# Filler products of TensorE taken out ahead of the cross scores and of the ranking in a decoder layer

## The chip, the cores and the metric

One core of one Trainium2 chip runs the whole layer in one launch. The metric is device time in microseconds of that launch. The engines are PE (TensorE: products, with its weight loads shown as PEld), DVE (VectorE), ACT (ScalarE), POOL (GpSimd) and SP (SyncE, which here only issues DMAs). They run side by side, each through its own list of instructions in order, and wait for each other on semaphores.

## The reference

The layer takes x (8 batches of 256 rows, 256 features) and a context of the same shape. It is post-norm and has three parts:

```
x = layernorm(x + self_attention(x))            # 16 heads of 16, causal, queries times a gate
x = layernorm(x + cross_attention(x, ctx, ctx)) # 16 heads of 16, masked keys, biases
x = layernorm(x + experts(x))                   # 8 experts, 256 -> 1024 -> 256, each row to its best 2
```

The experts' part has a router ahead of it: softmax(x @ Wr), the two largest of eight values of each row, and their weights scaled to a sum of 1.

## The kernel before

The program has two stages, one after the other: `attention` (both attentions and the router, some 580 us) and `experts` (the rest). The change lies in `attention`.

`attention` works by batches of 256 rows. There is a stream A for self attention and a stream C for cross attention. A stream turns rows into queries, keys and values (`features`, L645 to L650, and `values`), and then handles 16 heads. Queries and keys are each split into three bf16 parts; DMAs on SP's queue stack these parts along the partitions, six copies for the queries (`bring_q`, L438) and six for the keys, so that one product of bf16 operands has the precision of f32. A head has its scores computed twice: `scores_for_max` (L684 for C, L688 and L689 for A) writes them to the bank `pm`, from which DVE reads each row's largest value (L1114, L1117); when all 16 heads are through, DVE splits the maxima, PE transposes them (L702), ACT copies them (L970), a DMA adds them as further rows to the stacked queries (L443), and `scores` (L715, L719, L720) computes the scores again with the maximum subtracted. ACT takes the exponential (L959), and `weigh_four` (L735) multiplies by the values, four heads at a time.

The order of the work on each engine is written out by hand. `iteration(i, odd)` runs for i from 0 to 9 and has two loops over 21 steps s. In the first, PE computes the scores for the maxima of A, batch i, along with the scores of C, batch i-2, and works on the end of A's batch i-1: context keys, output product, then at s = 11 and 12 the transposed rows and the cross queries of batch i-1. In the second loop, PE computes the scores for the maxima of C, batch i-1, along with the scores of A, batch i; it ends C's batch i-2 and prepares A's batch i+1. The router of batch i-2 is spread over the second loop: the transposed rows at s = 12, `logits` at s = 13, and `places` at the last step. `places` ranks the rows that chose an expert: from the table `chosen`, which DVE writes (L1244), it computes with a triangle of ones how many rows stand ahead of each (L780, L781, L783); DVE makes slots of that (L1251 to L1262), and POOL scatters the rows to memory (L627).

`fill` (L661 to L665) is a helper that issues `count` products of 128 x 128 by 128 in bf16 from two constant tables, into a bank whose content nobody reads. It is called in three places of `attention`:

- in `scores_for_max`, at head 0 of a cross batch: 40 products into `pm`, after the wait for `max_read` and ahead of the waits for the stacked queries, the stacked keys and the mask rows. There are eight cross batches.
- in `places`, for all batches but the last: 24 products into `C.pp`, after the wait for `nm_evac` and ahead of the wait for `chosen_ready`. That makes seven rankings.
- at the end of the stage: 150 products, while the experts' stage is being prepared.

Five products each stand at two places at the very start, written out.

Of the kernel before, what the change touches and what calls it, by code (L numbers as in the profile page):

```python
# [14 lines left out]
P = 128  # L15
# [47 lines left out]
LAG = 5  # L63
WLAG = 2
FILL_FIRST = 5
FILL_QUERIES = 40
FILL_PLACES = 24
FILL_END = 150
FILL_START = 0
FOUR = 4  # L70
# [20 lines left out]
def wait(eng, sem, value):  # L91

    if value <= 0:
        return
    eng.wait_ge(sem, value)
# [190 lines left out]
def attention(nc, ctx, R, x, ctx_in, mask, w_q1, w_k1, w_v1, w_o1, gate_raw, wqT, bq, wkT, bk, wvT, bv,  # L286
# [10 lines left out]
    C = Stream(nc, ctx, R, "cross", True)  # L297
# [46 lines left out]
    pm = ctx.enter_context(nc.psum_tensor("pm", [P, 2, 512], F32))  # L344
# [64 lines left out]
    def has(i, shift):  # L409

        return 0 <= i + shift < B
# [222 lines left out]
    def _(pe):  # L634
# [27 lines left out]
        def fill(bank, count):  # L662

            for _ in range(count):
                pe.matmul(bank, identb[:], tri_qk[:], start=True, stop=True)  # L665

        def scores_for_max(T, b, par, h):

            if h == 0:
                wait(pe, max_read, T.head(b, h) - 1)  # L670
                if T.cross:
                    fill(pm[:, 0, 0:P], FILL_QUERIES)
                if T.cross and b == 0:
                    pe.wait_ge(const_ready, 2)
                wait(pe, T.q_stacked, 16 * PLACES * (b + 1))
                wait(pe, T.k_stacked, 16 * PLACES * (b + 1))
                if T.cross:
                    wait(pe, mask_stacked, 16 * (b + 1))
            wait(pe, max_read, T.head(b, h) - 1)
            q, k = T.qs[0:T.max_k, par, h], T.ks[0:T.max_k, par, h]  # L680
            bank = pm[:, h % 2]
            if T.cross:
                for t in range(TT):
                    last = pe.matmul(bank[:, t * S:(t + 1) * S], q[:, t * P:(t + 1) * P], k, start=True, stop=True)  # L684
            else:
                for t, o in ((0, 0), (1, P)):
                    n = (t + 1) * P
                    pe.matmul(bank[:, o:o + n], q[:, t * P:(t + 1) * P], k[:, 0:n], start=True, stop=False)  # L688
                    last = pe.matmul(bank[:, o + n - P:o + n], identb[:], tri_qk[:], start=False, stop=True)  # L689
            last.then_inc(max_full, 1)  # L690
# [82 lines left out]
        def places(b):  # L773

            if has(b, 1):
                wait(pe, C.nm_evac, b + 2)
                fill(C.pp[:, 0:P], FILL_PLACES)
            wait(pe, chosen_ready, b + 1)
            rows = chosen[:].rearrange("p t e -> p (t e)")
            pe.matmul(C.pp[:, 0:TT * E], upper[:], rows, start=True, stop=False)  # L780
            pe.matmul(C.pp[:, E:TT * E], all_ones[:], chosen[:, 0], start=False, stop=True)  # L781
            for t in range(TT):
                last = pe.matmul(C.pp[:, TT * E:(TT + 1) * E], all_ones[:], chosen[:, t],  # L783
                                 start=(t == 0), stop=(t == TT - 1))
            last.then_inc(places_full, 1)
# [57 lines left out]
        def iteration(i, odd):  # L843
            for s in range(H + LAG):
                if has(i, 0) and s < H:
                    scores_for_max(A, i, odd, s)
# [28 lines left out]
            for s in range(H + LAG):  # L875
                if has(i, -1) and s < H:
                    scores_for_max(C, i - 1, 1 - odd, s)
                if has(i, 0) and s >= LAG:
                    scores(A, i, odd, s - LAG)
                    if s >= LAG + WLAG and (s - LAG - WLAG) % FOUR == FOUR - 1:  # L880
                        weigh_four(A, i, (s - LAG - WLAG) // FOUR)
                if has(i, -1) and s == H + 1:
                    transpose_max(C, i - 1)
                if has(i, -2):
                    if s == WEIGHTED[1] and not has(i, -1):
                        wait(pe, places_read, i - 2)
                    end(C, i - 2, s, *((C.q_evac, i) if has(i, -1) else (C.nm_evac, i - 1)))
                if has(i, 1) and i > 0:
                    prepare(i + 1, s)
                if has(i, -1) and s == VALUES[1]:  # L890
                    if has(i, -2):
                        values(C, i - 1, C.res_done, i - 1)
                    else:
                        values(C, i - 1, C.q_evac, i)
                if has(i, -2) and s == X2_T:

                    wait(pe, C.ln_done, i - 1)
                    if has(i, -1):
                        wait(pe, C.v_evac, i)
                    transpose(C, x2[:, (i - 2) * TT:(i - 1) * TT], x2T_full)  # L900
                if has(i, -2) and s == LOGITS:
                    logits(i - 2)
                if has(i, -2) and s == H + LAG - 1:
                    places(i - 2)
# [1005 lines left out]
```

## Time and profile before

| | |
|---|---|
| three runs, median (lowest to highest) | 865.07 us (861.67 to 869.39) |
| profiled execution | 867.78 us |
| its span, first to last instruction | 866.0 us |
| its mean granted clock of PE | 0.907 |
| busy: PE, DVE, ACT, POOL | 675.4, 597.8, 363.3, 154.6 us |

The profiled execution is one run with the hardware profiler on. Times in its rows are microseconds from the first instruction. A row of a time line has the start, the time from the first start to the last end of a merged run of like instructions, the engine, the line of the kernel, the operation, what it writes and reads, its shape and how many there are; in brackets is how long the engine was idle before it and what released it. The granted clock is the share of TensorE's full clock of 2.4 GHz that was granted; it has two levels, 1.00 (2.4 GHz) and 0.50 (1.2 GHz), and a mean in between says that a stretch holds both.

### The profile page before, as it was taken

To read this page: it belongs to the slowest core of one execution; us is meant where nothing else is said; L and a number is where in the kernel's file an instruction comes from. 1 tells how busy PE (TensorE), PEld (TensorE's weight loads), DVE (VectorE), ACT (ScalarE), POOL (GpSimd) and SP (SyncE) were. 2 spreads that over 40 slices of the span, in tenths; PEclk is the share of its full clock that TensorE was granted. 3 is DMA by queue.
4 is the path that set the end of the run, shared out by engine and by line. 5 is a ranking of instruction groups with operands and counts; after the bars stand their busy time and mean duration, and the time that the engine had idled before them with its cause. 6 is when DMAs were issued, how large, how long until landed. Compare 5 with 4: busy or idle time off the path is not lost. (4 is left out here: it accounts for less than half of the span.)

```text
span 866.0 us, 16548 instructions
## 1 busy us (share of the span) xinstructions
PE 675.4 (78%) x6344; PEld 531.8 (61%) x6344; DVE 597.8 (69%) x1275; ACT 363.3 (42%) x624; POOL 154.6 (18%) x180
## 2 busy tenths in 40 slices
PE   4259678888988988889888777667999999999500
PEld 3236556665765765667656544266888999999500
DVE  3554576676776866867767537266999999988354
ACT  1014144345344434443454431405656666665213
POOL 2312022222240241132210401110000000000472
PEclk9578899999999999999999986877999999999855
DMA  4655965766749656657662430527978897786243
GB/s 134 85 121 129 141 79 99 131 117 90 125 97 149 78 115 116 80 127 128 117 82 62 120 47 2 171 79 270 337 233 267 277 326 258 279 273 206 86 127 110
DMA packets 100519, 127.14 MB, mean 147 GB/s; under 512 B 7608, under 2 KB 90072, under 8 KB 100440
## 3 DMA queue, kind: packets, MB, share of 16 engines
q1 hardware_dynamic: 80632, 95.01, 49.4%
q10 hardware_dynamic: 16736, 22.68, 8.7%
q0 software_dynamic: 3072, 8.39, 3.0%
q8 instruction: 50, 0.82, 0.5%
q14 instruction: 29, 0.24, 0.1%
HBM read 84.49 MB, written 16.00 MB: 116 GB/s over the span
## 5 line engine op out<-in xcount | busy, mean ns | idle before, releaser
L959 ACT ACTIVATE p<-ps 128x384 f32<-128x384 f32 (+1 forms) x256 | 131.9, 543 | 96.9 <-PE ps L715 48.1
L1114 DVE TENSOR_REDUCE cross_mx<-pm 128x2 f32<-128x512 f32 x128 | 84.3, 686 | 58.6 <-PE pm L684 58.6
L1623 PE MATMUL ph<-xTt,w 128*128 128x256 f16 (+1 forms) x1152 | 109.5, 256 | 0.0
L1635 PE MATMUL py<-w,hid 128*128 128x256 f16 x936 | 105.9, 273 | 0.0
L1623 PEld LDWEIGHTS ph<-xTt,w 128*128 128x128 f16 x1152 | 96.8, 99 | 9.7
L1635 PEld LDWEIGHTS py<-w,hid 128*128 128x128 f16 x936 | 91.2, 98 | 10.4
L1117 DVE TENSOR_REDUCE self_mx<-pm 128x3 f32<-128x384 f32 x128 | 68.4, 554 | 33.5 <-PE pm L689 32.2
L1677 ACT ACTIVATE hid<-ph 128x512 f16<-128x512 f32 (+1 forms) x96 | 49.3, 517 | 72.6 <-PE ph L1623 72.5
L688 PE MATMUL pm<-self_ks,self_qs 96*128 96x128 bf16 (+1 forms) x256 | 50.8, 255 | 28.8 <-DMA self_ks<-self_kp 17.3
L1593 POOL DMA_INDIRECT yg<-sorted_y,slot x32 | 30.7, 960 | 233.2 <-DMA sorted_y<-yt 223.8
L684 PE MATMUL pm<-cross_ks,cross_qs 99*128 99x256 bf16 x256 | 50.5, 286 | 14.7 <-DMA cross_qs<-cross_qp 8.6
L1804 DVE SCALAR_TENSOR_TENSOR w<-raw,tile_scale,w 128x2048 f16<-128x2048 f32 x23 | 54.0, 2347 | 6.9 <-ACT w L1658 6.9
L1811 DVE SCALAR_TENSOR_TENSOR w<-raw,tile_scale,w 128x2048 f16<-128x2048 f32 x24 | 56.4, 2348 | 2.4 <-ACT w L1665 2.2
L715 PE MATMUL ps<-cross_qs,cross_ks 102*128 102x256 bf16 x256 | 48.4, 287 | 12.0 <-ACT p L959 11.7
L627 POOL DMA_INDIRECT sorted_x<-x,slot x32 | 31.7, 990 | 141.6 <-DVE slot L1262 134.3
L719 PE MATMUL ps<-self_qs,self_ks 99*128 99x256 bf16 (+1 forms) x256 | 51.2, 260 | 5.6 <-DMA self_qs<-self_npT 3.4
L1791 DVE SCALAR_TENSOR_TENSOR hid<-ph,hid 128x512 f16<-128x512 f32 (+1 forms) x96 | 50.8, 582 | 4.9 <-ACT hid L1677 4.9
L1665 ACT ACTIVATE w<-raw,tile_scale 128x2048 f16<-128x2048 f32 x24 | 47.8, 1993 | 8.2 <-DVE yt L1799 6.3
L688 PEld LDWEIGHTS pm<-self_ks,self_qs 96*128 96x128 bf16 x256 | 24.6, 100 | 42.8 <-DVE self_mx L1117 21.1
L689 PE MATMUL pm<-tri_qk,identb 128*128 128x128 bf16 x256 | 50.6, 226 | 0.0
L1658 ACT ACTIVATE w<-raw,tile_scale 128x2048 f16<-128x2048 f32 x23 | 45.9, 1995 | 0.9 <-DMA raw<-w 0.9
L720 PE MATMUL ps<-tri_kq,identb 128*128 128x128 bf16 x256 | 45.0, 230 | 0.0
(304 smaller groups left out, 1185.3 us busy)
## 6 DMA issues: line engine op xcount, KB each, us to landing
raw<-w SPq DMA_DIRECT2D x48, 1024.0 KB, 6.2
raw<-w ACTq DMA_DIRECT2D x16, 1024.0 KB, 7.1
self_qs<-self_qp SPq DMA_DIRECT2D x48, 128.0 KB, 4.8
cross_ks<-cross_kp SPq DMA_DIRECT2D x48, 128.0 KB, 4.5
cross_qs<-cross_qp SPq DMA_DIRECT2D x48, 128.0 KB, 4.6
self_ks<-self_kp SPq DMA_DIRECT2D x42, 128.0 KB, 7.7
xin<-sorted_x SPq DMA_DIRECT2D x15, 256.0 KB, 6.2
sorted_y<-yt ACTq DMA_DIRECT2D x15, 256.0 KB, 5.2
```

Source lines behind the costliest of these rows:

```text
L684: last = pe.matmul(bank[:, t * S:(t + 1) * S], q[:, t * P:(t + 1) * P], k, start=True, stop=True)
L688: pe.matmul(bank[:, o:o + n], q[:, t * P:(t + 1) * P], k[:, 0:n], start=True, stop=False)
L689: last = pe.matmul(bank[:, o + n - P:o + n], identb[:], tri_qk[:], start=False, stop=True)
L719: pe.matmul(bank[:, o:o + n], k[:, t * P:(t + 1) * P], q[:, t * P:S], start=True, stop=False)
L959: act.activation(p[:, h % (2 * FOUR), 0:n], ps[:, h % 2, 0:n], ACT.Exp).then_inc(exp_done, 1)
L1114: last = dve.tensor_reduce(T.mx[:, :, h], bank.rearrange("p (t k) -> p t k", t=TT), X, ALU.max)
L1117: last = dve.tensor_reduce(T.mx[:, :, h], bank[:, 0:3 * P].rearrange("p (t k) -> p t k", t=3), X, ALU.max)
L1623: last = pe.matmul(o, w1[:, u, a, k, f * P:(f + 1) * P], xT[:, u, b, k, 0:n_rows], start=(n == k == 0), stop=(n == len(PRODUCTS) - 1 and k ...
L1635: last = pe.matmul(py[:, u, t * D:(t + 1) * D], hid[:, u, a, f, t * P:(t + 1) * P], w2[:, j % 3, b, f], start=(f == n == 0), stop=(f == FT ...
L1791: dve.scalar_tensor_tensor(hid[:, u, 1, 2 * f:2 * f + 2, rows], ph[:, f].rearrange("p (f t) -> p f t", f=2)[:, :, rows], 0.0, hid[:, u, 0, ...
L1804: dve.scalar_tensor_tensor(w1[:, j % 2, 1].rearrange("p k n -> p (k n)"), raw1[:, j % 2], scale[:, 0, column(j):column(j) + 1], w1[:, j % ...
L1811: dve.scalar_tensor_tensor(w2[:, j % 3, 1].rearrange("p k n -> p (k n)"), raw2[:, j % 2], scale[:, 1, column(j):column(j) + 1], w2[:, j % ...
```

## The change

Both calls of `fill` inside the two loops go, and so do their two constants. The waits around them stay where they are: at a cross start PE still waits for `max_read`, the stacked queries, the stacked keys and the mask rows, and in `places` for `nm_evac` and `chosen_ready`. The 150 products at the end of the stage and those at its start stay.

```diff
-FILL_QUERIES = 40
-FILL_PLACES = 24
 FILL_END = 150
...
             if h == 0:
                 wait(pe, max_read, T.head(b, h) - 1)
-                if T.cross:
-                    fill(pm[:, 0, 0:P], FILL_QUERIES)
                 if T.cross and b == 0:
                     pe.wait_ge(const_ready, 2)
                 wait(pe, T.q_stacked, 16 * PLACES * (b + 1))
...
             if has(b, 1):
                 wait(pe, C.nm_evac, b + 2)
-                fill(C.pp[:, 0:P], FILL_PLACES)
             wait(pe, chosen_ready, b + 1)
```

## Rows read from the trace of the kernel before

**Rows 1.** The page, parts 1 and 2: PE's busy time; its clock in 40 slices.

```profile
...
PE 675.4 (78%) x6344; PEld 531.8 (61%) x6344; DVE 597.8 (69%) x1275; ACT 363.3 (42%) x624; POOL 154.6 (18%) x180
...
PEclk9578899999999999999999986877999999999855
...
```

**Rows 2.** Time line of SP's queue ahead of cross starts: start, us, queue, line, tiles, count.

```profile
...
96.01 3.78 SPq L438 DMA_DIRECT2D cross_qs<-cross_qp  x6
...
210.28 3.78 SPq L438 DMA_DIRECT2D cross_qs<-cross_qp  x6
...
269.37 3.79 SPq L438 DMA_DIRECT2D cross_qs<-cross_qp  x6
...
503.54 4.91 SPq L438 DMA_DIRECT2D cross_qs<-cross_qp  x6
...
```

**Rows 3.** Time line of PE at cross starts: start, us, line, tiles, shape, count, idle before.

```profile
...
99.26 4.45 PE L665 MATMUL pm<-tri_qk,identb 128*128 128x128 bf16 x40
...
104.83 0.38 PE L684 MATMUL pm<-cross_ks,cross_qs 99*128 99x256 bf16 x2 [1.13 <-issue]
...
159.10 0.39 PE L684 MATMUL pm<-cross_ks,cross_qs 99*128 99x256 bf16 x2 [1.47 <-DMA cross_qs<-cross_qp]
...
216.72 2.40 PE L665 MATMUL pm<-tri_qk,identb 128*128 128x128 bf16 x40
...
219.03 0.39 PE L684 MATMUL pm<-cross_ks,cross_qs 99*128 99x256 bf16 x2
...
274.28 2.40 PE L665 MATMUL pm<-tri_qk,identb 128*128 128x128 bf16 x40
...
278.03 0.39 PE L684 MATMUL pm<-cross_ks,cross_qs 99*128 99x256 bf16 x2 [1.35 <-DMA cross_qs<-cross_qp]
...
506.79 2.40 PE L665 MATMUL pm<-tri_qk,identb 128*128 128x128 bf16 x40
...
511.99 0.61 PE L684 MATMUL pm<-cross_ks,cross_qs 99*128 99x256 bf16 x4 [2.80 <-DMA cross_qs<-cross_qp]
...
```

**Rows 4.** Time line of PE: self scores at 187.68, a ranking from 244.13.

```profile
...
187.68 0.22 PE L688 MATMUL pm<-self_ks,self_qs 96*128 96x128 bf16 x1
...
244.13 1.50 PE L665 MATMUL cross_pp<-tri_qk,identb 128*128 128x128 bf16 x24
...
246.55 0.18 PE L780 MATMUL cross_pp<-chosen,upper 128*128 128x16 bf16 x1 [0.91 <-DVE chosen L1244]
...
246.77 0.22 PE L688 MATMUL pm<-self_ks,self_qs 96*128 96x128 bf16 x1
...
```

**Rows 5.** Stretches: PE, PEld, DVE, ACT, POOL busy, granted clock, DMA share, GB/s.

```profile
...
93.30:96.40 3.10, 0.20 (x3) 0.00 (x0) 2.41 (x6) 0.50 (x2) 0.00 (x0) 1.00 0.03 10
...
97.30:104.00 6.70, 4.79 (x42) 4.34 (x42) 3.56 (x8) 0.37 (x1) 0.00 (x0) 0.50 1.10 137
...
112.80:115.40 2.60, 0.00 (x0) 0.00 (x0) 2.56 (x4) 0.49 (x1) 1.48 (x2) 1.00 0.36 88
...
176.00:180.00 4.00, 3.65 (x34) 2.65 (x38) 2.98 (x7) 1.91 (x5) 0.00 (x0) 0.90 1.16 121
...
180.00:184.00 4.00, 3.75 (x40) 2.31 (x36) 2.61 (x7) 2.36 (x6) 0.00 (x0) 0.68 0.57 57
...
244.00:248.00 4.00, 2.87 (x43) 2.46 (x41) 3.36 (x20) 0.87 (x2) 0.00 (x0) 1.00 0.04 10
...
282.00:286.00 4.00, 4.00 (x28) 3.31 (x27) 2.87 (x6) 0.61 (x2) 2.41 (x4) 1.00 0.02 8
...
527.40:544.30 16.90, 12.79 (x79) 7.80 (x80) 9.37 (x41) 4.42 (x9) 3.63 (x5) 0.50 0.15 49
...
```

**Rows 6.** Time line of PE and DVE at the seventh ranking, 535.6 to 538.4.

```profile
...
535.73 2.74 PE L665 MATMUL cross_pp<-tri_qk,identb 128*128 128x128 bf16 x24 [0.46 <-ACT cross_npT L970]
...
536.84 0.17 DVE L1244 TENSOR_SCALAR chosen<-rank 128x16 bf16<-128x16 f32 x1
...
538.27 0.22 PE L780 MATMUL cross_pp<-chosen,upper 128*128 128x16 bf16 x1
...
```

## The prediction

> **What bounds the kernel now.** I read the page first: PE is 78% busy, more than any other engine, and the mean granted clock is 0.907 [rows 1]. Its slices show a 7 and some 8s among the attention stages. A product that does no useful work can matter in two ways here, by the time it takes on PE and by what it does to that clock, so I then looked for each in its own view.
>
> The first view is the time line of PE and of SP's queue around a cross start (the first cross scores of a batch). There are eight of these. Ahead of each, SP issues six copies of the stacked queries, then PE runs 40 fillers, then come the scores. From the first issue of the six copies to the scores it takes 8.82 us in the first batch (104.83 less 96.01), 8.75 (219.03 less 210.28), 8.66 (278.03 less 269.37) and 8.45 in the last (511.99 less 503.54) [rows 2, 3]; the four others lie between these. The fillers end at very different distances ahead: in the batch at 274.28 PE still sat idle for 1.35 us after them and was released by the copies, in the last for 2.80 us [rows 3]. What sets the start is thus the copies, not PE.
>
> The second view is the same around a ranking (24 fillers, then the products that rank the chosen rows, then the self scores of the next batch but one). Fillers start at 244.13, take 1.50 us, and PE then sits idle for 0.91 us until DVE has written "chosen" at 246.55 [rows 4]. Six of the seven look like that to 0.01 us.
>
> The third view is busy time and clock by stretch. The attention stages between 128 and 481 us repeat with a period of 59 us: the cross starts at 219.03 and 278.03 are 59.00 apart [rows 3]. Right after a cross start PE is busy for 4.00 of 4 us [rows 5], so there it is the bound; later in the period it waits by turns for DVE, for ACT and for copies, each of which had waited for PE before. I read this as one chain that runs through all engines, in which time lost on PE is handed on for the most part.
>
> **The change part by part.** It removes 8 x 40 products ahead of the cross scores and 7 x 24 ahead of the ranking. Nothing is added or moved, no DMA and no wait changes.
>
> *The fillers' own time.* At 2.40 us for 40 [rows 3] and 1.50 us for 24 [rows 4] they keep PE for some 30 us, and I cost their absence at nothing. At the cross starts the cover is the copies above; without it, it would be worth up to 2.4 us a start. Closest to the path is the start at 219.03, where the scores follow the fillers with no idle time; but its 8.75 us from the first issue is what the others have that did wait for the copies, so there is at most 0.1 us in it. At six rankings the cover is DVE's work up to "chosen". The seventh is different: at 535.73 the clock is at the lower level, the 24 take 2.5 us, "chosen" is written at 536.84 + 0.17 and the ranking starts at 538.27 only [rows 6]. It could start 1.2 us earlier; but what comes next, the scores of the last batch, needs a copy issued at 535.70, so the gain is between 0 and 1.2 us, and I take 0.5.
>
> *The clock at the cross starts.* Without the fillers PE is idle from where they began: 5.57 us in the first batch, 5.20 in the last, 3.75 at 274.28 and 3.8 to 3.9 at three more, 2.31 at 216.72 and one more alike [rows 3]. What idleness does is in the rows of the clock. After a stretch of 3.1 us in which PE was busy for 0.20, still at 1.00, the clock went to 0.50 and stayed there for 6.7 us [rows 5]. Idle for the whole 2.60 us from 112.80, between denser work, it stayed at 1.00 [rows 5]. So an idle stretch of 3.75 us and more should bring a fall to 1.2 GHz nearly each time, and one of 2.3 us, which comes after sparse work, often. What does a fall cost? The cheapest case has a direct measurement. Between 176 and 184 the rows show 0.90 and 0.68 of the clock, that is 0.8 and 2.6 us at the lower level, 3.4 us in all [rows 5]; in that period it took 28.58 us from cross start to self scores (159.10 to 187.68), in the next one, at full clock, 27.74 (219.03 to 246.77) [rows 3, 4]. A fall of 3.4 us costs 0.84 us where PE waits a good deal. Where PE has no idle time, half of the stretch is lost: 1.7 us, and 3.4 us for one twice as long, as the one at 97.3. The bounds for one start are therefore 0 and 3.4; after a cross start PE is fully busy, so I stand nearer 1.7 than 0.84: 1.5 us. Eight starts: +12.0 us. The first and the last have less to lose, since the clock is low around them already, but they have the longest idle stretch; I leave them at the same price.
>
> The Trainium skill states the direction in "TensorE: Matmul & The Clock Gate" (Part 1: What's actually happening): the throttled state is the default, and activity releases it. By that rule the fillers are what holds the clock up through the wait, and the 0.50 after the idle stretch agrees with it [rows 5].
>
> *The clock at the rankings.* Idle time grows from 0.91 to 2.42 us (244.13 to 246.55) [rows 4], shorter than the stretch that fell for certain and about as long as the one that held. Before it PE is less than dense, so I give a fall 2 in 3. The work around it is less dense than after a cross start (busy for 2.87 of 4 us [rows 5]), so the measured 0.84 us is the price; bounds 0 and 1.7. Six rankings at 2/3 x 0.84: +3.4 us. At the seventh the clock is low anyway.
>
> **Sum:** 0 - 0.5 + 12.0 + 3.4 = +14.9 us on the profiled execution's 867.8 us (a span of 866.0 and 1.8 around it), 882.7. That execution stands 2.7 us above the median of the three runs, 865.1; against the median it is 880.0 us, 1.7% more.
>
> **The rivals.** A run can tell apart about 1%, 8.7 us.
>
> (a) *Absorbed.* The falls come, but what PE loses after a start is made good before the next, in its waits for DVE and ACT and in the 8.7 us of the copies, which begin with the queries' evacuation and not with PE's last product. For it: the slow stretch of 179 passed on 0.84 of its 1.7 us only, and PE is idle over a fifth of the time. Against it: no idle time at all after a cross start. At a third of my price it is +5 us, 870. A fall only after the longest idle stretches gives much the same.
>
> (b) *One ramp.* The same page (Part 1) says that for modelling "the ramp penalty is <1% of a typical kernel span". By that the time stays the same. As a mechanism of this kernel: the clock, once fallen, comes back once, at the price of one stretch of 6.7 us at half, 3.4 us, so 868.5. Against it: the attention stages have fourteen places where PE falls idle anew.
>
> (c) *The clock stays down.* From 527.4 to 544.3 it was at 0.50 for 16.9 us on end, though PE was busy for 12.8 of them [rows 5]. If a fall at a cross start lasts into the following work for over 7 us in every period, the price per start rises to 3.4 us and more, and that of a ranking to 1.7: -0.5 + 27 + 10 = +37, 902.
>
> (d) *Faster.* The fillers, and not the copies, set the cross starts; PE's queue reaches the scores later because of them. Place: the line of the 40 fillers; price: 7 x 2.40 + 4.45 = 21 us if all eight starts move up, 844. It decides where a score follows its fillers with no idle time, which is so at 219.03 and at one more start; those two alone are worth under 5 us, 861, and the clock would have to hold. Against it stands the idle time for the copies at the others.
>
> **How the numbers follow.** My forecast, a time between 874 and 892 by the two-sided doubt on 1.5 us and on the share of falls: 0.57. Rival (a): 0.20. (b): 0.05. (c) or a good part of the way to it: 0.13. (d): 0.05, nearly all of it within or near the small case. The predicted time is the first, 880. The range leaves out most of (d), and the upper half of (c): 866 to 896. Slower by over 1% (above 873.7) are nearly all of the forecast, (c), and a little of (a): 0.72. Within 1%: most of (a), (b), the small case of (d), the rim of the forecast: 0.24. Faster by over 1%: 0.04.
>
> **What would show it.** The cross scores in a steady period still start 8.5 to 8.8 us after the first of the six copies, with an idle time of about 3.8 us before them that is put down to the copies (right for the zero cost; if the starts come earlier, (d)). The ranking still begins when "chosen" is written. The mean granted clock falls from 0.907 to about 0.87 to 0.88, fourteen falls of some 4 us each; at 0.90 the falls did not come, at 0.84 it is (c). The slow stretches stand right behind cross starts and rankings, and the period there is 61 us and not 59.0. If the clock falls as said and the period stays 59 us, it is (a). The sum is wrong above all if one fall costs less or more than 1.5 us; the time from a cross start to the next self scores, 27.74 us now, reads that directly.

## The result and the profile after

The kernel took 896.57 us (895.74 to 896.88, four runs) against 867.23 us (861.67 to 874.91, four runs): a ratio of 1.035, with an interval of 1.0304 to 1.0397. It is slower by 29 us, and I had forecast 15. The profiled execution took 896.66 us, its span is 894.9, 28.9 more than the 866.0 before.

The page of the changed kernel, parts 1 and 2, beside [rows 1]:

```profile
...
PE 674.9 (75%) x5856; PEld 516.4 (58%) x5856; DVE 598.1 (67%) x1275; ACT 363.3 (41%) x624; POOL 154.6 (17%) x180
...
PEclk9669689789889889989997998677999999999955
...
```

PE's busy time is the same, 674.9 us against 675.4, although 488 products have gone. What they took has been filled by other products that run longer; the slices of the clock, nearly all 9 through the middle before, now hold 8s and two 7s. The mean granted clock is 0.870, down from 0.907.

SP's queue at two cross starts (the one of batch 3 and that of batch 5, counted from 0), first issue of the six query copies, beside [rows 2]:

```profile
...
282.55 3.79 SPq L436 DMA_DIRECT2D cross_qs<-cross_qp  x6
...
412.05 3.79 SPq L436 DMA_DIRECT2D cross_qs<-cross_qp  x6
...
```

PE around the ranking at 258 and around the cross starts of batches 3, 4 and 5, beside [rows 3, 4]. In brackets is the idle time before a row:

```profile
...
258.10 0.17 PE L775 MATMUL cross_pp<-chosen,upper 128*128 128x16 bf16 x1 [2.33 <-DVE chosen L1239]
...
258.34 0.22 PE L684 MATMUL pm<-self_ks,self_qs 96*128 96x128 bf16 x1
...
287.01 0.61 PE L711 MATMUL ps<-cross_qs,cross_ks 102*128 102x256 bf16 x4
...
291.32 0.58 PE L680 MATMUL pm<-cross_ks,cross_qs 99*128 99x256 bf16 x2 [3.70 <-issue]
...
322.04 0.26 PE L684 MATMUL pm<-self_ks,self_qs 96*128 96x128 bf16 x1
...
356.04 0.58 PE L680 MATMUL pm<-cross_ks,cross_qs 99*128 99x256 bf16 x2 [3.75 <-issue]
...
386.82 0.26 PE L684 MATMUL pm<-self_ks,self_qs 96*128 96x128 bf16 x1
...
420.86 0.59 PE L680 MATMUL pm<-cross_ks,cross_qs 99*128 99x256 bf16 x2 [3.74 <-issue]
...
450.04 0.22 PE L684 MATMUL pm<-self_ks,self_qs 96*128 96x128 bf16 x1
...
```

From the first copy to the cross scores it takes 8.77 us (291.32 less 282.55) and 8.81 (420.86 less 412.05), as before: the fillers' own time was worth nothing. The idle time of 3.70 us is put down to "issue", but it ends with the copies: the last of them lands at 291.23 us. The ranking, at 258.10, still begins when "chosen" is written, now after 2.33 us of idle time.

What has grown are the two stages in between. Cross start to self scores took 27.72 to 27.74 us at full clock; it now takes 30.72 us in batch 3 (291.32 to 322.04), 30.78 in batch 4 (356.04 to 386.82) and 29.18 in batch 5 (420.86 to 450.04). Self scores to the next query copy took 22.60 us; it takes 24.21 after 258.34 and 25.23 after 386.82. Busy time and granted clock in those stretches, with the columns of [rows 5]:

```profile
...
287.70:290.60 2.90, 0.00 (x0) 0.00 (x0) 0.00 (x0) 0.83 (x2) 0.00 (x0) 1.00 1.17 122
...
291.40:297.40 6.00, 6.00 (x33) 3.95 (x33) 2.76 (x5) 1.17 (x2) 0.00 (x0) 0.50 0.64 198
...
297.60:301.60 4.00, 4.00 (x25) 3.24 (x23) 2.48 (x5) 0.02 (x1) 1.90 (x3) 1.00 0.01 2
...
355.60:356.00 0.40, 0.00 (x0) 0.00 (x0) 0.00 (x0) 0.00 (x0) 0.00 (x0) 0.50 1.17 115
...
356.10:362.30 6.20, 6.20 (x34) 4.06 (x35) 2.76 (x5) 1.17 (x2) 0.00 (x0) 0.50 0.62 192
...
420.45:420.80 0.35, 0.00 (x0) 0.00 (x0) 0.00 (x0) 0.00 (x0) 0.00 (x0) 0.50 1.15 105
...
420.90:423.70 2.80, 2.80 (x20) 1.81 (x24) 1.38 (x2) 0.58 (x1) 0.00 (x0) 0.50 1.07 328
...
423.90:427.90 4.00, 4.00 (x32) 3.15 (x25) 2.38 (x5) 0.59 (x1) 0.34 (x1) 1.00 0.17 54
...
386.40:393.00 6.60, 6.42 (x38) 4.45 (x39) 3.02 (x16) 1.17 (x2) 3.69 (x4) 0.50 0.49 153
...
```

The stretch from 287.7 is empty on PE, at full clock. In the next one PE is busy for 6.00 of 6.0 us at 0.50, then at full clock again. In batch 3 the cross scores run at the lower level from 291.32 to some 297.5, 6.2 us; half of that is 3.1, and the stage is 3.00 us longer. In batch 4 it is 6.3 us, half 3.15, and 3.06 longer. In batch 5 it is 2.9 us, half 1.45, and 1.46 longer. In all three the clock falls within the wait, 0.5 to 0.6 us ahead of the scores (the short rows at 355.60 and 420.45 are at 0.50 with PE empty).

Where the 28.9 us lie, from the starts of all batches: up to the first cross start -0.3; the six stages from cross start to self scores +17.9; those from there to the next copy +9.8; the seventh batch's cross start to the last batch's copy +2.5; the seven further waits for the copies +0.3; the last cross start to the experts' first product -2.2; the experts' stage +0.9.

Not all of the +17.9 stands right behind a cross start. Two of the six stages (batches 0 and 2) hold a second slow stretch further on that the kernel before lacks there: the clock is at 0.50 from 116.6 to 123.4 us, and from 249.7 to 253.1 us, which is 22.7 us behind the start at 227.04. What brought these on is not shown.

### The profile page after: what moved, and what is told of

It is laid out like the page before. It is cut to its first block and busy times, and to the rows that moved or that the text cites. A ratio compares the mean times of both kernels' runs of the same rounds, so it can differ in the third digit from the quotient of the medians.

```text
span 894.9 us, 15580 instructions
## 1 busy us (share of the span) xinstructions
PE 674.9 (75%) x5856; PEld 516.4 (58%) x5856; DVE 598.1 (67%) x1275; ACT 363.3 (41%) x624; POOL 154.6 (17%) x180
## 5 line engine op out<-in xcount | busy, mean ns | idle before, releaser
L680 PE MATMUL pm<-cross_ks,cross_qs 99*128 99x256 bf16 x256 | 55.9, 311 | 36.5 <-issue 26.1
L680 PEld LDWEIGHTS pm<-cross_ks,cross_qs 99*128 99x128 bf16 x256 | 22.1, 108 | 57.5 <-issue 41.7
```

## The experiments

Theory 1 was this reading: a wait in which PE is idle lowers the clock, the work behind it runs at 1.2 GHz for some us, and half of that is lost and handed on in full. Rivals: the two places are not additive; part is absorbed, as I had assumed; the products help by being there and not by filling the idle time.

**Ranking fillers out alone** (`cross_only`).

```diff
             if has(b, 1):
                 wait(pe, C.nm_evac, b + 2)
-                fill(C.pp[:, 0:P], FILL_PLACES)
```

> The 40 fillers at the eight cross starts stay, the 24 at the seven rankings are out. Theory 1 (the fallen clock, handed on in full): the stage from self scores to the first query copy, 22.6 us in the kernel before and 24.1 to 25.2 after the change, is again 24 to 25 us, while cross start to self scores goes back to about 27.7; in sum +8 to +12 us on the kernel before, some 1.2%. Rival (the two places are not additive, falls at a cross start cause those at the ranking): the stage goes back to 22.6 us, no more than +3 us in sum.

Measured: a ratio of 1.0152 (1.0115 to 1.019), 13 us. PE at the second ranking and SP's next query copy:

```profile
...
249.19 0.17 PE L779 MATMUL cross_pp<-chosen,upper 128*128 128x16 bf16 x1 [2.34 <-DVE chosen L1243]
...
249.43 0.22 PE L688 MATMUL pm<-self_ks,self_qs 96*128 96x128 bf16 x1
...
```

```profile
...
273.58 3.81 SPq L438 DMA_DIRECT2D cross_qs<-cross_qp  x6
...
```

```profile
...
246.00:250.00 4.00, 1.54 (x24) 0.97 (x16) 3.38 (x15) 1.04 (x3) 0.00 (x0) 1.00 0.02 6
...
250.80:254.20 3.40, 3.40 (x23) 2.11 (x21) 1.73 (x6) 1.10 (x2) 2.59 (x3) 0.50 0.67 193
...
```

From self scores to the copy it is 24.15 us (249.43 to 273.58), and 24.13 to 24.15 in all five periods, 1.54 more than before. The stretch from 250.8 shows why: 3.4 us at 0.50 with PE busy throughout, half of which is 1.7. The stage ahead of it is 27.8 us in four of five periods. So the ranking's part does not come from the cross starts. In sum it is a little above what theory 1 said: in the profiled execution the copies landed 0.5 us later at two starts (9.29 and 9.33 us from first copy to scores, at full clock), and one cross stage met a slow stretch of its own.

**Cross-start fillers out alone** (`ranking_only`).

```diff
                 wait(pe, max_read, T.head(b, h) - 1)
-                if T.cross:
-                    fill(pm[:, 0, 0:P], FILL_QUERIES)
```

> The 24 fillers at the rankings stay, the 40 at the cross starts are out. Theory 1: cross start to self scores stays at 30.7 to 31.3 us (27.7 in the kernel before), self scores to the first query copy goes back to 22.6; +17 to +21 us on the kernel before, 2.2%. Rival (not additive): +25 us and more, the ranking's part then comes from here. The copies still take 8.5 to 8.9 us from first issue to cross scores under both.

Measured: 1.0196 (1.0172 to 1.022), 17 us. PE at the cross start and self scores of batch 3:

```profile
...
284.42 0.38 PE L682 MATMUL pm<-cross_ks,cross_qs 99*128 99x256 bf16 x2 [2.28 <-issue]
...
314.60 0.18 PE L778 MATMUL cross_pp<-chosen,upper 128*128 128x16 bf16 x1 [0.91 <-DVE chosen L1242]
...
314.82 0.22 PE L686 MATMUL pm<-self_ks,self_qs 96*128 96x128 bf16 x1
...
```

Cross start to self scores is 30.40 us (284.42 to 314.82), between 29.28 and 30.50 in the last five, all of them less than the 30.7 to 31.3 that theory 1 expected; self scores to the copy is 22.60 or 22.61 us as before, so with its 24 fillers the ranking, idle for 0.91 us as before, costs nothing. The two halves cost 1.5% and 2.0%, the whole change 3.5%: in total they add up within the intervals. By stage they do not in the profiled executions: the six cross stages grow by 12.3 us here and the stages behind a ranking by 7.7 us in `cross_only`, against 17.9 and 9.8 with both out, where more of the slow stretches are long ones. So the rival is excluded as the main cause, but some effect of one place on the other is not.

**One start alone** (`one_start`).

```diff
-                if T.cross:
+                if T.cross and b != 3:
                     fill(pm[:, 0, 0:P], FILL_QUERIES)
```

> The 40 fillers are out at one of the eight cross starts alone, that of batch 3 (near 278 us). Theory 1: PE idles some 3.8 us there, the clock falls within that, and stays at 1.2 GHz for 3 to 6.2 us of full work; that period's cross start to self scores is 29.2 to 30.9 us where it was 27.72, so 1.5 to 3.1 us more, and nothing later gives any back: the self scores to the next copy stay at 22.6. Rival (absorbed, as my price of 0.84 us for the fall at 179 supposes in part): under 1 us. The sum of the whole program moves by less than its own spread.

Measured: 864.83 us in one execution, within the spread. PE and SP around that start, then the stretches behind it:

```profile
...
272.43 0.61 PE L715 MATMUL ps<-cross_qs,cross_ks 102*128 102x256 bf16 x4
...
276.63 0.59 PE L684 MATMUL pm<-cross_ks,cross_qs 99*128 99x256 bf16 x2 [3.58 <-issue]
...
305.90 0.22 PE L688 MATMUL pm<-self_ks,self_qs 96*128 96x128 bf16 x1
...
```

```profile
...
328.50 4.12 SPq L438 DMA_DIRECT2D cross_qs<-cross_qp  x6
...
```

```profile
...
276.70:279.90 3.20, 3.20 (x24) 1.77 (x23) 1.39 (x2) 0.58 (x1) 0.00 (x0) 0.50 1.09 333
...
280.20:284.00 3.80, 3.80 (x28) 3.25 (x25) 2.53 (x6) 0.58 (x1) 0.49 (x1) 1.00 0.03 9
...
```

PE is idle for 3.58 us, the clock falls, and PE works at 0.50 for 3.2 us with no idle time. Cross start to self scores is 29.27 us (276.63 to 305.90), 1.55 more than 27.72. The stage behind it is 22.60 us (305.90 to 328.50), so nothing is given back. This speaks against absorption at the one start tried: the fall costs about half of the time that PE works at 0.50 (1.55 against 1.6 us), and the accounts of the changed kernel above agree.

**The same products behind the wait** (`late_fill`).

```diff
-                if T.cross:
-                    fill(pm[:, 0, 0:P], FILL_QUERIES)
...
                 if T.cross:
                     wait(pe, mask_stacked, 16 * (b + 1))
+                    fill(pm[:, 0, 0:P], FILL_QUERIES)
```

> The same 40 products stand at each cross start, but behind the waits for the copies and the mask rows, so on the path; those of the ranking stay. Theory 1: PE idles 3.8 us as in the changed kernel and the clock falls as there; the products then cost their own 2.4 us at the upper level or 4.3 at the lower, and take up a part of the slow stretch that useful work would have paid for. From first issue to cross scores 11.5 to 13.2 us (8.75 before), cross start to self scores 28 to 29.5; in all +27 to +38 us on the kernel before. Rival (the products help by being there, wherever they stand, or it is not the idle time that lowers the clock): cross start to self scores back at 27.7 and +18 to +20 us.

Measured: 1.043 (1.0398 to 1.0462), 37 us. SP's first copy and PE behind it, batch 3:

```profile
...
282.09 3.79 SPq L438 DMA_DIRECT2D cross_qs<-cross_qp  x6
...
```

```profile
...
290.87 3.85 PE L665 MATMUL pm<-tri_qk,identb 128*128 128x128 bf16 x40 [3.70 <-issue]
...
294.56 0.38 PE L683 MATMUL pm<-cross_ks,cross_qs 99*128 99x256 bf16 x2
...
```

PE is idle for 3.70 us as in the changed kernel, the 40 products then take 3.85 us, and the scores start 12.47 us after the first copy (8.7 before). The 40 products cost their own time here and still leave the stage at 27.7 to 28.9 us. The same 320 products gain 17 us ahead of the wait and lose 21 behind it, against having none of them.

**Half as many** (`half_fill`).

```diff
-FILL_QUERIES = 40
-FILL_PLACES = 24
+FILL_QUERIES = 20
+FILL_PLACES = 12
```

> Half the products at each place: 20 at the cross starts, 12 at the rankings. Theory 1 (what counts is how long PE stays idle): idle time of some 2.6 us at the cross starts and 1.6 to 1.7 us at the rankings, between the kernel before (1.4 and 0.9) and the changed one (3.7 and 2.4). Falls come at part of the starts, not at all: mean granted clock 0.88 to 0.90, +6 to +20 us on the kernel before. Rival (a few products at the place are enough to hold the clock): within 3 us of the kernel before. Second rival (half the fillers are as bad as none): +29 us.

Measured: 1.0248 (1.0215 to 1.028), 21 us, just above what theory 1 allowed and nearer to no fillers than to all. Cross starts and self scores of batches 2 and 3 in the profiled execution (at 881.4 us one of the quicker two of its six):

```profile
...
225.13 0.39 PE L684 MATMUL pm<-cross_ks,cross_qs 99*128 99x256 bf16 x2 [2.59 <-DMA cross_qs<-cross_qp]
...
252.86 0.22 PE L688 MATMUL pm<-self_ks,self_qs 96*128 96x128 bf16 x1
...
286.36 0.61 PE L684 MATMUL pm<-cross_ks,cross_qs 99*128 99x256 bf16 x2 [3.07 <-DMA cross_qs<-cross_qp]
...
316.89 0.22 PE L688 MATMUL pm<-self_ks,self_qs 96*128 96x128 bf16 x1
...
```

Batch 2 is idle for 2.59 us and keeps its 27.73 us; batch 3 is idle for 3.07 us and takes 30.53. Batch 5 is idle for 2.56 us and takes 30.65. Some 2.6 us of idle time is on the edge, as the two rows of 2.6 and 3.1 us in [rows 5] had it. It is not idle time alone that decides: at the rankings PE is idle for only 1.58 us, and yet in three of five periods the stage from self scores to the copy takes 24.17 to 24.24 us in place of 22.60.

**More of them** (`cover`: 60 and 38; `more_fill`: other counts at six idle waits, of which the cut below shows four).

```diff
-FILL_QUERIES = 40
-FILL_PLACES = 24
+FILL_QUERIES = 60
+FILL_PLACES = 38
```

> 60 products at the cross starts and 38 at the rankings, so that they last about as long as the waits behind them. Theory 1: the falls at these places are gone already with 40 and 24, so there is little to gain; where PE reaches the start late (216.7 and 393.8 in the kernel before) 60 products last 3.5 us against an idle time of 2.3 us and delay the scores by up to 1.2 us each, the first start by 1.0 us more at the lower clock, and the seventh ranking by up to 1.5 us. -1 to +6 us. Rival (the idle time left over still costs clock): -3 to -6 us, a mean clock above 0.915.

Measured: 0.999 (0.9963 to 1.0017), no change, though the profiled execution had a mean clock of 0.921, against 0.896 to 0.919 in 19 executions of the kernel before. At the start of batch 3:

```profile
...
269.92 3.80 SPq L438 DMA_DIRECT2D cross_qs<-cross_qp  x6
...
```

```profile
...
276.26 3.52 PE L665 MATMUL pm<-tri_qk,identb 128*128 128x128 bf16 x60
...
279.61 0.38 PE L684 MATMUL pm<-cross_ks,cross_qs 99*128 99x256 bf16 x2
...
```

Here PE reached the fillers late; 60 of them end at 279.6, so the scores wait for the fillers, 9.69 us behind the first copy. The seven waits behind the first take 64.8 us in all, where they took 61.0 in the kernel before. So what the clock gains the path loses; that the two cancel by this alone is not shown.

```diff
+                if not T.cross and b == 0:
+                    fill(pm[:, 0, 0:P], 30)
                 wait(pe, T.m_stacked, 16 * (b + 1))
...
-                    fill(pm[:, 0, 0:P], FILL_QUERIES)
+                    fill(pm[:, 0, 0:P], FILL_QUERIES if b < B - 1 else 80)
...
-                fill(C.pp[:, 0:P], FILL_PLACES)
+                fill(C.pp[:, 0:P], FILL_PLACES if b < B - 2 else 8)
+            else:
+                fill(pm[:, 0, 0:P], 36)
```

> The kernel before with fillers added at six waits where PE sits idle and the clock is or falls low: 16 and 30 around the first transposed maxima and their copy (58 to 62 us), 80 in place of 40 at the last cross start, 8 in place of 24 at the seventh ranking, 50 ahead of the last batch's transposed rows, 36 ahead of its ranking. Theory 1: the clock comes back up to 7 us sooner after 62 us and stays up over 513 to 520 us, each 3.4 us of full work regained is 1.7 us; -3 to -8 us on the kernel before, mean clock 0.92 or more. Rival (these stretches are bound by the waits for DVE, ACT and copies, not by PE's speed): within 2 us.

Measured: 1.0015 (0.9992 to 1.0037), no change. Three stretches of it:

```profile
...
62.00:66.00 4.00, 3.22 (x45) 2.16 (x43) 0.00 (x0) 2.60 (x6) 0.00 (x0) 1.00 0.87 265
...
513.70:520.40 6.70, 4.82 (x51) 3.06 (x47) 4.50 (x10) 0.58 (x1) 0.00 (x0) 1.00 0.00 0
...
529.60:549.90 20.30, 15.29 (x86) 6.74 (x85) 8.34 (x39) 7.54 (x15) 4.47 (x5) 0.50 0.38 129
...
```

The first two are at full clock where they were at the lower level before, as meant (513.7 to 520.4 was a stretch at 0.50). But from 529.6 on PE still spends 20.3 us at 0.50, 3.4 more than the 16.9 of [rows 5], and the -3 to -8 us of theory 1 did not come. Whether the rival is right for these places stays open: in the profiled execution the last cross start to the experts took 76.4 us, against 80.2 in the kernel before, but the copies landed late at most starts (9.2 to 9.6 us from first copy to scores at six of them), and the seven waits behind the first took 3.7 us more. No version here beats the kernel before.

**The seventh ranking alone** (`last_ranking`).

```diff
             if has(b, 1):
                 wait(pe, C.nm_evac, b + 2)
-                fill(C.pp[:, 0:P], FILL_PLACES)
+                if b < B - 2:
+                    fill(C.pp[:, 0:P], FILL_PLACES)
```

> The 24 fillers are out at the seventh ranking alone (near 536 us), where the clock is low and 'chosen' is there before they end. My step of the prediction: the ranking starts 0.3 to 1.2 us sooner, the last batch's scores up to 1 us, nothing else changes. Theory 1 for the 2.2 us by which the changed kernel was quicker from the last cross start to the experts: it is mostly this and another place of the slow stretches there; last cross start to the experts' first product 79 to 80 us here against 80.2. Rival: it is this wait alone, 78 us.

Measured: 873.32 us in one execution, at the upper end of what the kernel before shows. DVE and PE at that ranking:

```profile
...
538.29 0.41 PE L702 MATMUL cross_pp<-identb,cross_np 128*48 128x128 bf16 x2 [2.35 <-DVE cross_np L1132]
...
540.26 0.17 DVE L1245 TENSOR_SCALAR chosen<-rank 128x16 bf16<-128x16 f32 x1
...
540.58 0.17 PE L781 MATMUL cross_pp<-chosen,upper 128*128 128x16 bf16 x1 [1.88 <-DVE chosen L1245]
...
541.61 1.04 PE L715 MATMUL ps<-cross_qs,cross_ks 102*128 102x256 bf16 x4 [0.78 <-DMA cross_qs<-cross_npT]
...
```

The ranking starts 0.15 us after "chosen" ends, where it waited 1.26 us for its fillers before; from the transposed maxima (538.29 here, 534.87 before) to the ranking it is 2.29 us instead of 3.40, to the last batch's scores 3.32 instead of 3.55, since those then wait for a copy. So 0.2 us of my 0.5. Last cross start to the experts is 81.5 us, outside what either theory said. It is 76.4 to 81.5 over all kernels of this study and 78.0 in the changed one, with slow stretches in different places; the changed kernel's -2.2 us there stays without a proven cause.

This execution showed something else, at cross starts where its code is that of the kernel before:

```profile
...
271.13 3.79 SPq L438 DMA_DIRECT2D cross_qs<-cross_qp  x6
...
```

```profile
...
277.62 3.76 PE L665 MATMUL pm<-tri_qk,identb 128*128 128x128 bf16 x40
...
281.22 0.38 PE L684 MATMUL pm<-cross_ks,cross_qs 99*128 99x256 bf16 x2
...
```

The clock was low over the fillers themselves (40 of them took 3.76 us and not 2.40), and the scores waited for them, 10.09 us after the copy; it is 10.07 to 10.11 us at three starts in a row. These starts have the code of the kernel before, so it should be able to meet this too; none of its starts in the trace does.

## Why the prediction was wrong

The direction, the cause and, in the main, the places were right; the size was half of the measured one, and the time lies 0.6 us above the range.

- *Fillers' own time, nothing.* Right: 8.77 and 8.81 us from first copy to cross scores, and the ranking still ends its wait with "chosen". Rival (d) is out. (One of the starts that I had between 8.45 and 8.82 us took 8.84.)
- *Seventh ranking, -0.5 us.* Right in kind; 0.2 us of it reached the next scores. That a start could be reached late by PE and then be set by its fillers, which I put at 0.1 us, is larger in some executions (the 10.09 us above).
- *Price of a fall at a cross start, 1.5 us.* This is the step that failed. It measured 3.00, 3.06 and 1.46 us in batches 3, 4 and 5; over the first six cross stages it is 17.9 us, 3.0 each, and over eight starts I had 12.0. I took a value between 0.84 us, read off the stretch near 179, and 1.7, half of 3.4. Both halves of that were wrong. The 0.84 comes from a stretch where PE waits for others (at full clock, one period later, it is busy for 2.54 of 3.40 us, the first row below), and I had myself shown that PE has no idle time behind a cross start, so half of the slow work was the price. And the length: I took 3.4 us as the case, and PE worked at the lower level for 6.2, 6.3 and 2.9 us behind the three starts shown. The 6.7 us at 97.3 in [rows 5] was such a case, right behind an idle stretch, and I used it as a bound only. What makes one fall long and another short is not shown: the idle time was 3.70, 3.75 and 3.74 us.
- *Rankings, 2 in 3 times 0.84 us.* Too low in both factors. With them alone out, all five stages behind a ranking grew, by 1.53 to 1.55 us; in the changed kernel by 1.45 to 2.63, 9.8 us in all, where six at 0.56 made 3.4. I had read the work there as less dense off the row from 244.00 to 248.00, which holds the wait itself; behind it PE is busy for 3.40 of 3.40 us (the second row below), so here too half of the slow work is the price.
- *Absorbed, rival (a).* Not what the runs show: +1.55 us at the single start and then 22.60 us, unchanged, and 27.7 us in the stages of the changed kernel. *One ramp, rival (b).* The Trainium skill's figure, under 1% of a span in "TensorE: Matmul & The Clock Gate" (Part 1), is about one warm-up; the runs show 3.5% where idle waits recur. *(c)* was nearest in size, but its condition, over 7 us in every period, did not hold: the clock did come back behind each start, within 3 to 6.3 us in batches 3 to 5. It stayed low for 9.2 us behind that of batch 6.
- *Mean clock 0.87 to 0.88.* It was 0.870, the lower rim. A period of 61 us was forecast; from the second to the sixth cross start it was 64.2 to 64.8.

Two stretches of the kernel before at full clock: the place of the stretch near 179 one period later, and the work behind a ranking.

```profile
...
239.20:242.60 3.40, 2.54 (x35) 1.65 (x33) 2.78 (x10) 2.14 (x6) 0.00 (x0) 1.00 0.86 89
...
248.20:251.60 3.40, 3.40 (x36) 2.63 (x35) 1.91 (x6) 1.57 (x4) 2.63 (x3) 1.00 0.63 186
...
```

What helps is work ahead of the wait's end, in place of the idle time: `late_fill` lost 21 us with the products behind the wait, and `half_fill`, with longer idle times than the kernel before, lost 21 us of the 29. The Trainium skill's rule that activity releases the throttle, in "TensorE: Matmul & The Clock Gate" (Part 1: What's actually happening), agrees with both.

## What to carry to other kernels

Before a product that does nothing is taken out, ask what follows the wait that it fills. If PE is the bound there, half of every microsecond at the lower level is lost, and the clock comes back only after a stretch of work; here an idle wait of 3.7 us cost up to 3.1 us although the filler itself was free. Price a fall from a stretch where PE is as busy as behind the wait in question, not from the nearest fall in the trace. And put such products ahead of the wait and keep them shorter than it: behind it, or longer than it, they are on the path.

## What the runs showed of the hardware

- Idle time of 3.6 to 3.75 us ahead of a cross start brought the clock down at each start shown, 2.6 us at some and not at others, 1.4 us (the kernel before) at none shown. At a ranking 2.3 us brought it down in each of five periods (`cross_only`), 1.6 us in three of five (`half_fill`), 0.9 us in none.
- For the same idle time a fall is dear or cheap: 6.2 us of work at 1.2 GHz behind it in batches 3 and 4, 2.9 in batch 5 and 3.2 in `one_start`. All four falls came within the wait, 0.63, 0.50, 0.46 and 0.08 us ahead of the scores in this order, so the two earlier falls were the dear ones. Whether that is the cause was not tested.
- The kernel before spreads over 864.4 to 874.7 us in 19 runs, the changed one over 1.1 us in four. In one profiled execution of code like the former's, three cross starts in a row were 1.3 us late with the clock low over the fillers. That this is what its spread consists of was not tested.
